# Contextual-position attention: the position logits as 48 more projection columns, units of two tiles of both positions, one section instead of two

## The chip, the cores and the metric

One core of one Trainium2 chip runs the whole program. The metric is the device time of one execution in microseconds (us); lower is better. The kernel before took 4346.16 us, the median of 3 runs (4344.17 to 4351.9).

## The reference, cut to what matters

The program is a chain of six residual blocks on `x` of (2, 1024, 128), in float32: window attention, a mixture of experts, causal attention, the mixture again, then the block below, then a six-layer local attention stack, a linear attention and the stack again. The change is inside the block below. Its "sequence" axis has length S = 2 and its "batch" axis 1024, so each head sees only two positions.

```python
def _L1_attn_a_ref(x, Wq, bq, Wk, bk, Wv, bv, Wo, bo, pos_emb):   # 16 heads of 8
    def _cope(query, attn_logits, pos_emb):
        gates = jax.nn.sigmoid(attn_logits)
        pos = jnp.cumsum(gates[..., ::-1], axis=-1)[..., ::-1]
        pos = jnp.minimum(pos, NPOS_MAX - 1)
        pos_ceil = jnp.ceil(pos).astype(jnp.int32)
        pos_floor = jnp.floor(pos).astype(jnp.int32)
        logits_int = jnp.einsum('hbsd,dn->hbsn', query, pos_emb[0])
        logits_ceil = jnp.take_along_axis(logits_int, pos_ceil, axis=-1)
        logits_floor = jnp.take_along_axis(logits_int, pos_floor, axis=-1)
        w = pos - pos_floor.astype(pos.dtype)
        return logits_ceil * w + logits_floor * (1.0 - w)
    q, k, v = (split_heads(x @ W + b) for W, b in ((Wq, bq), (Wk, bk), (Wv, bv)))
    attn_logits = jnp.einsum('hbsd,hbtd->hbst', q, k) * scale
    attn_logits = attn_logits + _cope(q, attn_logits, pos_emb)
    attn = jax.nn.softmax(attn_logits, axis=-1)
    out = jnp.einsum('hbst,hbtd->hbsd', attn, v)
    return out.transpose(2, 1, 0, 3).reshape(S, B, D_MODEL) @ Wo + bo

x = x + _L1_attn_a_ref(_layernorm(x, axis=-1), ...)
```

With two positions a position index never exceeds 2, so only the columns 0, 1 and 2 of `pos_emb` are needed.

## The kernel before

`X` lies on the chip as 16 tiles of 128 rows by 128 features; tiles 0 to 7 are the first position, 8 to 15 the second. The block runs between two all-engine barriers (`fence`). For each of four groups of four tiles of one position, VectorE normalises, TensorE transposes and projects to 384 columns (Q, K, V), and VectorE adds the bias out of PSUM. As tile i of the second position lies in another group than tile i of the first, the products of Q and K begin only when all four groups are projected. VectorE then makes the four dot products of all tiles, the three position logits (six products of Q with a table row, each reduced by head), the softmax over two positions and the weighted values. After a barrier in the middle of the block TensorE transposes and projects the result, GpSimd adds the output bias to `X`, and VectorE adds the projection.

Of the kernel before, what the change touches and what calls it, by code (L numbers as in the profile page):

```python
# [9 lines left out]
ALU = mybir.AluOpType  # L10
# [43 lines left out]
def build(nc, t, out):  # L54
    ctx = ExitStack()
    with ctx:
# [3 lines left out]
        def signals(names):  # L60
            made = [ctx.enter_context(nc.semaphore(n)) for n in names.split()]
            every.extend(made)
            return made
# [41 lines left out]
        def se(name, *shape):  # L105
            return first.enter_context(nc.sbuf_tensor(name, list(shape), F32))
# [7 lines left out]
        c_w, c_bqkv = se("c_w", P, 3 * D), se("c_bqkv", P, 3 * D)  # L114
        c_wo, c_bo, c_pos = se("c_wo", P, D), se("c_bo", P, D), se("c_pos_rows", P, DH, 3)
# [18 lines left out]
        def group(src, g):  # L134
            return src[:, 4 * g:4 * g + 4, :]
# [28 lines left out]
        def load_early():  # L164
# [14 lines left out]
            pairs += [(c_pos[:, d, :], t["c_pos"][0, d:d + 1, 0:3].to_broadcast([P, 3])) for d in range(DH)]  # L179
# [582 lines left out]
        def causal_attention():  # L762
# [156 lines left out]
        proj_mm, qkv_out, tanh_in, tanh_out, logit_out, prob_out, wo_mm, wo_out, bias_in = signals(  # L919
            "c_proj_mm c_qkv_out c_tanh_in c_tanh_out c_logit_out c_prob_out c_wo_mm c_wo_out c_bias_in")  # L920
# [6 lines left out]

        def cope_attention():
            with ExitStack() as own:
                def sl(name, *shape):  # L930
                    return own.enter_context(nc.sbuf_tensor("c_" + name, list(shape), F32))
                w, bqkv, wo, bo, pos_rows = c_w, c_bqkv, c_wo, c_bo, c_pos
                qkv = sl("qkv", P, NT, 3 * D)
                prod, prod2 = sl("prod", P, TB, D), sl("prod2", P, TB, D)
                dots = sl("dots", P, 2, 2, P)
                tab = sl("tab", P, 2, 3, P)
                gates = sl("gates", P, 2, 2, P)
                w1, w2 = sl("w1", P, 2, 2, P), sl("w2", P, 2, 2, P)
                d1, d2 = sl("d1", P, 2, P), sl("d2", P, 2, P)
                mx = sl("mx", P, 2, P)  # L940
                att = sl("att", P, NT, D)

                def part(s, n):
                    return qkv[:, TB * s:TB * (s + 1), n * D:(n + 1) * D]

                def pe():
                    for g in range(NG):
                        norm_turn(g, xn4[:, g % 2, :, :])
                        te.wait_ge(xT_out, g + 1)
                        if g >= 1:  # L950
                            te.wait_ge(qkv_out, g)
                        for j in range(4):
                            m = te.matmul(PS[:, 1 + j, 0:3 * D], xT4[:, g % 2, j * P:(j + 1) * P], w[:, :], start=True, stop=True)
                        m.then_inc(proj_mm)

                def act():
                    for g in range(NG):
                        ac.wait_ge(turn_mm, g + 1)
                        if g >= 2:
                            ac.wait_ge(proj_mm, g - 1)  # L960
                        ac.copy(xT4[:, g % 2, :], PS[:, 7 * (g % 2), :]).then_inc(xT_out)
                    ac.wait_ge(tanh_in, 1)
                    ac.activation(gates[:, :, :, :], dots[:, :, :, :], ACT.Tanh, scale=float(DH) ** -0.5 / 2).then_inc(tanh_out)
                    ac.wait_ge(logit_out, 1)
                    ac.activation(dots[:, :, :, :], dots[:, :, :, :], ACT.Exp).then_inc(prob_out)

                def dve():
                    scale, two = float(DH) ** -0.5, [P, 2, 2, P]

                    def then(m):  # L970
                        V.step(m)
                        V.wait()

                    norm_stats(0, X)
                    for g in range(NG):
                        if g < NG - 1:
                            norm_stats(g + 1, X)
                        norm_apply(g, X, xn4[:, g % 2, :, :])
                        ve.wait_ge(proj_mm, g + 1)
                        ve.tensor_tensor(group(qkv, g), PS[:, 1:5, 0:3 * D], over(bqkv[:, :], 1, [P, 4, 3 * D]), ALU.add).then_inc(qkv_out)  # L980
                    ve.wait_ge(qkv_out, NG)
                    for s in range(2):
                        for k in range(2):
                            then(ve.tensor_tensor(prod[:, :, :], part(s, 0), part(k, 1), ALU.mult))
                            then(ve.tensor_reduce(heads(dots[:, s, k, :]), split(prod[:, :, :]), AX, ALU.add))
                        for n in range(3):
                            pos = pos_rows[:, :, n].unsqueeze(1).unsqueeze(1).to_broadcast(full)
                            then(ve.tensor_tensor(split(prod[:, :, :]), split(part(s, 0)), pos, ALU.mult))
                            m = ve.tensor_reduce(heads(tab[:, s, n, :]), split(prod[:, :, :]), AX, ALU.add)
                            if (s, n) != (1, 2):  # L990
                                then(m)
                    m.then_inc(tanh_in)
# [5 lines left out]
                    ve.tensor_scalar(w2[:, :, :, :], gates[:, :, :, :], 1.0, 0.0, ALU.subtract, ALU.max)  # L998
                    ve.tensor_tensor(d1[:, :, :], tab[:, :, 1, :], tab[:, :, 0, :], ALU.subtract)
                    then(ve.tensor_tensor(d2[:, :, :], tab[:, :, 2, :], tab[:, :, 1, :], ALU.subtract))  # L1000
# [3 lines left out]
                    then(ve.tensor_tensor(w1[:, :, :, :], w1[:, :, :, :], over(tab[:, :, 0, :], 2, two), ALU.add))  # L1004
# [9 lines left out]
                    for s in range(2):  # L1014
                        for k, to in ((0, prod), (1, prod2)):
                            a = over(heads(dots[:, s, k, :]), 3, full)
                            m = ve.tensor_tensor(split(to[:, :, :]), split(part(k, 2)), a, ALU.mult)
                        then(m)
                        then(ve.tensor_tensor(att[:, TB * s:TB * (s + 1), :], prod[:, :, :], prod2[:, :, :], ALU.add))

                def pool():
                    for g in range(NG):
                        norm_root(g)

# [4 lines left out]
                fence()  # L1029

                def pe_out():
                    for g in range(NG):
                        par = g % 2
                        if g >= 2:
                            te.wait_ge(xT_out, g - 1)
                        for j in range(4):
                            m = te.transpose(PS[:, 7 * par, j * P:(j + 1) * P], att[:, 4 * g + j, :], ident[:, :])
                        m.then_inc(turn_mm)
                        te.wait_ge(xT_out, g + 1)
                        if g >= 2:  # L1040
                            te.wait_ge(wo_out, g - 1)
                        for j in range(4):
                            m = te.matmul(PS[:, 1 + par, j * P:(j + 1) * P], xT4[:, par, j * P:(j + 1) * P], wo[:, :], start=True, stop=True)
                        m.then_inc(wo_mm)

                def act_out():
                    for g in range(NG):
                        ac.wait_ge(turn_mm, g + 1)
                        if g >= 2:
                            ac.wait_ge(wo_mm, g - 1)  # L1050
                        ac.copy(xT4[:, g % 2, :], PS[:, 7 * (g % 2), :]).then_inc(xT_out)

                def pool_out():
                    for g in range(NG):
                        gp.tensor_tensor(group(X, g), group(X, g), over(bo[:, :], 1, [P, 4, D]), ALU.add).then_inc(bias_in)

                def dve_out():
                    for g in range(NG):
                        ve.wait_ge(wo_mm, g + 1)
                        ve.wait_ge(bias_in, g + 1)  # L1060
                        ve.tensor_tensor(group(X, g), PS[:, 1 + g % 2, :].rearrange("p (j d) -> p j d", j=4), group(X, g), ALU.add).then_inc(wo_out)

                pe_out()
                act_out()
                pool_out()
                dve_out()
# [811 lines left out]
def tables():  # L1878
# [3 lines left out]
    c["a_headmask"] = (np.arange(P)[:, None] % 32 // A_DH == np.arange(4)[None, :]).astype(f)  # L1882
    c["f_lower"] = (np.arange(E_N)[None, :] < np.arange(E_N)[:, None]).astype(f).reshape(-1)
# [59 lines left out]
```

## Time and profile before

| What | Value |
|---|---|
| Median of 3 runs | 4346.16 us |
| The profiled execution's own time / its span | 4355.26 us / 4354.0 us |
| Mean granted TensorE clock | 0.924 |
| Busy: PE, VectorE, ScalarE, GpSimd | 3861.5, 3055.7, 2565.4, 2642.3 us |
| Window 695 to 719 us: PE / VectorE busy, granted clock | 13.32 / 9.00 us, 0.70 |
| Window 719 to 746 us: PE / VectorE busy, granted clock | 0.00 / 26.03 us, 0.51 |
| Window 746 to 765 us: PE / VectorE busy, granted clock | 0.00 / 17.24 us, 0.50 |
| Window 765 to 785 us: PE / VectorE busy, granted clock | 9.45 / 8.73 us, 0.76 |

The first four lines are of the whole program; the windows are stretches of the block's span, the last one with the start of the next stack in it. A granted clock of 0.5 is the lower of TensorE's two levels (1.2 GHz), 1.0 the upper (2.4 GHz). "Idle <- X" in a row says how long the engine stood still before the instruction, and which instruction released it.

### The profile page before, as it was taken

What the parts mean: (1) busy time and instruction counts of PE and PEld (TensorE: products, weight loads), DVE (VectorE), ACT (ScalarE), POOL (GpSimd) and SP (SyncE); (2) the same over time, 40 slices, a digit from 0 to 9 for tenths busy, and PEclk for the clock granted to TensorE, in tenths of its full rate; (3) what the DMA queues carried; (4) which work ended last, traced back from release to release, by engine and by line L of the source; (5) the groups of instructions that cost most, each with busy time, mean ns of one, the idle gap of its engine ahead of it and who ended that gap; (6) DMA issues with size and microseconds to landing.
All of it is one profiled execution on the core that took longest, in us unless ns stands there. A gap on an engine that the chain in (4) does not pass through costs nothing. (4 is left out here: it accounts for less than half of the span.)

```text
span 4354.0 us, 158762 instructions
## 1 busy us (share of the span) xinstructions
PE 3861.5 (89%) x66864; PEld 2706.7 (62%) x66864; DVE 3055.7 (70%) x6301; ACT 2565.4 (59%) x4921; POOL 2642.3 (61%) x2220
## 2 busy tenths in 40 slices
PE   7988792799999999999999536999999999999996
PEld 5655561466666766667666424666666676666764
DVE  4456576777777778777787357778777777877773
ACT  3335360466767666666676304666666666766764
POOL 2039092676676767667676206766666677767772
PEclk7569896899999999999999757999999999999998
DMA  3000000132333323333333101333333233333222
GB/s 97 1 1 1 1 1 0 43 95 65 93 80 77 88 72 87 82 82 82 77 86 84 38 0 41 87 76 86 78 84 80 74 88 84 78 80 80 67 71 55
DMA packets 303234, 276.83 MB, mean 64 GB/s; under 512 B 158136, under 2 KB 201664, under 8 KB 302528
## 3 DMA queue, kind: packets, MB, share of 16 engines
q1 hardware_dynamic: 302528, 266.68, 24.1%
q8 instruction: 533, 8.73, 0.9%
q14 instruction: 173, 1.42, 0.1%
HBM read 51.58 MB, written 1.05 MB: 12 GB/s over the span
## 5 line engine op out<-in xcount | busy, mean ns | idle before, releaser
L1350 PE MATMUL PS<-l_wqkv,XNT 128*128 128x512 f32 x768 | 392.1, 633 | 0.6 <-issue 0.4
L1344 PE MATMUL PS<-l_wqkv,XNT 128*128 128x512 f32 x768 | 381.1, 619 | 2.5 <-issue 1.5
L1337 PE MATMUL PS<-l_wqkv,XNT 128*128 128x512 f32 x768 | 368.8, 603 | 6.1 <-DVE l_UQ L1619 2.3
L1492 ACT ACTIVATE m_sq<-PS 128x512 f32<-128x512 f32 x384 | 225.9, 595 | 197.4 <-PE PS L1344 160.6
L1492 ACT ACTIVATE l_sq<-PS 128x512 f32<-128x512 f32 x384 | 226.0, 595 | 197.3 <-PE PS L1344 160.4
L1758 POOL TENSOR_TENSOR l_Pm<-l_Pm,l_rs 128x1024 f32<-128x1024 f32 x96 | 182.8, 1904 | 237.1 <-DVE l_rs L1629 237.1
L1758 POOL TENSOR_TENSOR m_Pm<-m_Pm,m_rs 128x1024 f32<-128x1024 f32 x96 | 182.8, 1904 | 233.2 <-DVE m_rs L1629 233.2
L1647 DVE TENSOR_TENSOR XN<-PS,XN 128x128 f32<-128x128 f32 x192 | 56.1, 292 | 281.4 <-PE PS L1396 281.4
L1616 DVE TENSOR_TENSOR l_QR<-PS,l_rot 128x512 f32<-128x512 f32 x192 | 131.7, 686 | 164.8 <-ACT l_sq L1492 158.5
L1616 DVE TENSOR_TENSOR m_QR<-PS,l_rot 128x512 f32<-128x512 f32 x192 | 131.7, 686 | 164.2 <-ACT m_sq L1492 158.0
L1753 POOL TENSOR_TENSOR m_QR<-m_QR,m_UQ 128x1024 f32<-128x1024 f32 x96 | 227.7, 2372 | 19.8 <-DVE m_UQ L1619 19.8
L1753 POOL TENSOR_TENSOR l_QR<-l_QR,l_UQ 128x1024 f32<-128x1024 f32 x96 | 227.7, 2372 | 19.5 <-DVE l_UQ L1619 19.5
L212 POOL TENSOR_TENSOR rstd<-rstd,minus_half 128x4 f32<-128x4 f32 x40 | 41.7, 1044 | 307.2 <-DVE rstd L208 307.2
L1753 POOL TENSOR_TENSOR m_KR<-m_KR,m_UK 128x1024 f32<-128x1024 f32 x96 | 226.8, 2363 | 0.2 <-DVE m_UK L1619 0.2
L1753 POOL TENSOR_TENSOR l_KR<-l_KR,l_UK 128x1024 f32<-128x1024 f32 x96 | 226.7, 2362 | 0.2 <-DVE l_UK L1619 0.2
L1634 DVE TENSOR_REDUCE l_sums<-l_sq 128x16 f32<-128x1024 f32 x192 | 219.1, 1182 | 0.0
L1634 DVE TENSOR_REDUCE m_sums<-m_sq 128x16 f32<-128x1024 f32 x192 | 219.1, 1182 | 0.0
L1366 PEld LDWEIGHTS PS<-m_V,m_pT 64*32 64x32 f32 x12288 | 131.6, 106 | 126.6 <-issue 66.5
L1366 PEld LDWEIGHTS PS<-l_V,l_pT 64*32 64x32 f32 x12288 | 132.2, 106 | 123.2 <-issue 70.8
L1350 PEld LDWEIGHTS PS<-l_wqkv,XNT 128*128 128x128 f32 x768 | 133.5, 194 | 116.8 <-issue 100.0
L1344 PEld LDWEIGHTS PS<-l_wqkv,XNT 128*128 128x128 f32 x768 | 130.9, 190 | 115.6 <-issue 96.1
L1366 PE MATMUL PS<-m_V,m_pT 64*32 64x64 f32 x12288 | 153.1, 227 | 49.4 <-DMA m_V<-m_Vt 35.5
(363 smaller groups left out, 11342.7 us busy)
## 6 DMA issues: line engine op xcount, KB each, us to landing
l_V<-l_Vt SPq DMA_DIRECT2D x576, 128.0 KB
m_V<-m_Vt SPq DMA_DIRECT2D x576, 128.0 KB
l_V<-l_Vt SPq DMA_DIRECT2D x384, 64.0 KB
m_V<-m_Vt SPq DMA_DIRECT2D x384, 64.0 KB
l_wqkv<-l_wqkv_dram SPq DMA_DIRECT2D x144, 128.0 KB, 2.4
l_rot<-l_rot_dram SPq DMA_DIRECT2D x48, 256.0 KB, 3.9
l_wo<-l_wo_dram SPq DMA_DIRECT2D x24, 256.0 KB, 3.5
l_w<-l_w_dram SPq DMA_DIRECT2D x12, 341.0 KB
```

The lines of the kernel that those rows point to most:

```text
L212: gp.tensor_tensor(rstd[:, g % 2, :], rstd[:, g % 2, :], minus_half[:, 0:4], ALU.pow).then_inc(rstd_out)
L1337: te.matmul(PS[:, b, :], tile_T(n), weights(n, b * 512, (b + 1) * 512), start=True, stop=True).then_inc(q_pr)
L1344: te.matmul(PS[:, 2 + b, :], tile_T(n), weights(n, INNER + b * 512, INNER + (b + 1) * 512), start=True, stop=True).then_inc(k_pr)
L1350: m = te.matmul(PS[:, r, :], tile_T(n), wv, start=True, stop=True)
L1366: m = te.matmul(PS[LW * w:LW * (w + 1), 6 + r, c * LD:(c + 1) * LD], pT[64 * r:64 * r + 64, c, LW * w:LW * (w + 1)], V2[64 * r:64 * r + 64 ...
L1492: ac.activation(sq[:, c, b * 512:(b + 1) * 512], PS[:, 2 * c + b, :], ACT.Square).then_inc(sq_out)
L1616: ve.tensor_tensor(R[:, n % 2, heads, :], src, over(rot[:, par, 2 * c, i, :], 1, [P, 8, LD]), ALU.mult)
L1634: ve.tensor_reduce(sums2[:, c * LH:(c + 1) * LH, 0], sq[:, c, :].rearrange("p (h d) -> p h d", d=LD), AX, ALU.add).then_inc(ssr_out)
L1647: ve.tensor_tensor(Y[:, i, :], PS[:, 5, 0:D], Y[:, i, :], ALU.add).then_inc(y_add)
L1753: gp.tensor_tensor(R[:, n % 2, :, :], R[:, n % 2, :, :], U[:, :, :], ALU.add).then_inc((aq_out, ak_out)[c])
L1758: gp.tensor_tensor(pm, pm, over(rs[:, :], 2, [P, 16, 2 * LW]), ALU.mult).then_inc(pn_out)
```

## The change

The block is rewritten as one section. A table of 48 columns (16 heads by 3 positions) is built once from `wq` and the position rows, and appended to the projection weights and to the bias, so that each projection has 432 columns. The four units are now two tiles of the first position with the same two tiles of the second, so the dot products of a unit follow its own projection. LayerNorm's statistics of all 16 tiles come first, and ScalarE applies them. The middle barrier is gone; the output bias is a matmul with one row of ones into PSUM. The arithmetic of the gates and the softmax on VectorE stays one pass over all tiles.

```diff
-            pairs += [(c_pos[:, d, :], t["c_pos"][0, d:d + 1, 0:3].to_broadcast([P, 3])) for d in range(DH)]
+            pairs += [(c_pos[h * DH:(h + 1) * DH, :], t["c_pos"][0, :, 0:3]) for h in range(H)]
+            pairs += [(c_head[:, :], t["c_head"]), (c_bq[:, :], column("c_bq"))]
...
+                def tile(u, j):
+                    return TB * (j // 2) + 2 * u + j % 2
...
                 def pe():
-                    for g in range(NG):
-                        norm_turn(g, xn4[:, g % 2, :, :])
-                        te.wait_ge(xT_out, g + 1)
-                        if g >= 1:
-                            te.wait_ge(qkv_out, g)
+                    te.transpose(PS[:, 7, 0:P], w[:, 0:D], ident[:, :]).then_inc(cwT_mm)
+                    te.wait_ge(cwT_out, 1)
+                    te.wait_ge(cE_out, 1)
+                    table = E[:, :, :].rearrange("p n h -> p (n h)")
+                    te.matmul(PS[:, 7, P:P + 3 * H], wqT[:, :], table, start=True, stop=True)
+                    te.matmul(PS[:, 7, 2 * P:2 * P + 3 * H], c_bq[:, 0:1].to_broadcast([P, P]), table, start=True, stop=True).then_inc(ctab_mm)
+                    for u in range(NG):
+                        te.wait_ge(cxn_out, u + 1)
+                        if u:
+                            te.wait_ge(cxT_out, u)
                         for j in range(4):
-                            m = te.matmul(PS[:, 1 + j, 0:3 * D], xT4[:, g % 2, j * P:(j + 1) * P], w[:, :], start=True, stop=True)
-                        m.then_inc(proj_mm)
+                            m = te.transpose(PS[:, 0, j * P:(j + 1) * P], xn[:, u, j, :], ident[:, :])
+                        m.then_inc(cxT_mm)
+                        te.wait_ge(cxT_out, u + 1)
+                        if u:
+                            te.wait_ge(cqkv_out, u)
+                        else:
+                            te.wait_ge(ctab_out, 2)
+                        for j in range(4):
+                            m = te.matmul(PS[:, 1 + j, 0:C_N], xT[:, j * P:(j + 1) * P], w[:, :], start=True, stop=True)
+                        m.then_inc(cproj_mm)
+                    te.wait_ge(cready, 1)
+                    for u in range(NG):
+                        te.wait_ge(catt_out, u + 1)
+                        if u:
+                            te.wait_ge(caT_out, u)
+                        for j in range(4):
+                            m = te.transpose(PS[:, 5, j * P:(j + 1) * P], att[:, u, j, :], ident[:, :])
+                        m.then_inc(caT_mm)
+                        te.wait_ge(caT_out, u + 1)
+                        if u:
+                            te.wait_ge(cx_out, u)
+                        te.matmul(PS[:, 6, :], ones[0:1, :], over(bo[0:1, :], 1, [1, 4, D]), start=True, stop=False, skip_group_check=True)
+                        for j in range(4):
+                            m = te.matmul(PS[:, 6, j * D:(j + 1) * D], aT[:, j * P:(j + 1) * P], wo[:, :], start=False, stop=True, skip_group_check=True)
+                        m.then_inc(co_mm)
...
                 def act():
...
+                    for u in range(NG):
+                        for j in range(4):
+                            n = tile(u, j)
+                            m = ac.activation(xn[:, u, j, :], X[:, n, :], ACT.Identity, scale=root[:, n:n + 1], bias=shift[:, n:n + 1])
+                        m.then_inc(cxn_out)
+                        ac.wait_ge(cxT_mm, u + 1)
+                        if u:
+                            ac.wait_ge(cproj_mm, u)
+                        ac.copy(xT[:, :], PS[:, 0, :]).then_inc(cxT_out)
...
                 def dve():
+                    def products(u):
+                        ve.wait_ge(cproj_mm, u + 1)
+                        ve.tensor_tensor(qkv[:, u, :, :], PS[:, 1:5, 0:C_N], over(bqkv[:, :], 1, [P, 4, C_N]), ALU.add).then_inc(cqkv_out)
+                        ve.wait_ge(cqkv_out, u + 1)
+                        keys = qkv[:, u, :, D:2 * D].rearrange("p (k i) d -> p k i d", k=2)
+                        for s in range(2):
+                            q = over(qkv[:, u, 2 * s:2 * s + 2, 0:D], 1, [P, 2, 2, D])
+                            m = ve.tensor_tensor(prod[:, s, :, :].rearrange("p k (i d) -> p k i d", i=2), keys, q, ALU.mult)
+                        then(m)
+                        return ve.tensor_reduce(dots[:, u, :, :]..., prod[:, :, :, :]..., AX, ALU.add)
+                    def weigh(u):
+                        for s in range(2):
+                            for k in range(2):
+                                weight = over(dots[:, u, k, 2 * H * s:2 * H * (s + 1)].rearrange("p (i h) -> p i h", i=2), 3, [P, 2, H, DH])
+                                m = ve.tensor_tensor(prod[:, s, k, :]..., qkv[:, u, 2 * k:2 * k + 2, 2 * D:3 * D]..., weight, ALU.mult)
+                        then(m)
+                        ve.tensor_tensor(att[:, u, :, :]..., prod[:, :, 0, :], prod[:, :, 1, :], ALU.add).then_inc(catt_out)
+                        ve.wait_ge(catt_out, u + 1)
+                    def put_out(u):
+                        ve.wait_ge(co_mm, u + 1)
+                        ve.tensor_tensor(unit(X, u), PS[:, 6, :]..., unit(X, u), ALU.add).then_inc(cx_out)
...
-                        for n in range(3):
-                            pos = pos_rows[:, :, n].unsqueeze(1).unsqueeze(1).to_broadcast(full)
-                            then(ve.tensor_tensor(split(prod[:, :, :]), split(part(s, 0)), pos, ALU.mult))
-                            m = ve.tensor_reduce(heads(tab[:, s, n, :]), split(prod[:, :, :]), AX, ALU.add)
...
+                    for u in range(NG):
+                        m = products(u)
...
+                    ve.tensor_tensor(rows(d1[:, :, :]), table(1), table(0), ALU.subtract)
+                    V.step(ve.tensor_tensor(rows(d2[:, :, :]), table(2), table(1), ALU.subtract))
                     ve.wait_ge(tanh_out, 1)
...
+                    for u in range(NG):
+                        weigh(u)
+                        if u >= 2:
+                            put_out(u - 2)
+                    for u in (NG - 2, NG - 1):
+                        put_out(u)
...
-                fence()
-
-                def pe_out():
...
-                def pool_out():
-                    for g in range(NG):
-                        gp.tensor_tensor(group(X, g), group(X, g), over(bo[:, :], 1, [P, 4, D]), ALU.add).then_inc(bias_in)
...
```

## Rows read from the trace of the kernel before

**Rows 1.** Timeline of the projection: start us, us, engine, line, tiles [idle before <- releaser]
```profile
685.05 1.76 DVE L980 TENSOR_TENSOR c_qkv<-PS,c_bqkv 128x1536 f32<-128x1536 f32 x1 [7.37 <-PE PS L953]
...
691.08 5.20 PE L953 MATMUL PS<-c_w,xT 128*128 128x384 f32 x8 [0.68 <-ACT xT L961]
...
696.32 1.76 DVE L980 TENSOR_TENSOR c_qkv<-PS,c_bqkv 128x1536 f32<-128x1536 f32 x1 [7.09 <-PE PS L953]
```

**Rows 2.** Groups of instructions, 690 to 785 us: busy us, mean ns | idle before
```profile
L988 DVE TENSOR_TENSOR c_prod<-c_qkv,c_pos_rows 128x1024 f32<-128x1024 f32 x6 | 9.3, 1542 | 0.2
L989 DVE TENSOR_REDUCE c_tab<-c_prod 128x128 f32<-128x1024 f32 x6 | 7.3, 1220 | 0.2
...
L984 DVE TENSOR_TENSOR c_prod<-c_qkv 128x1024 f32<-128x1024 f32 x4 | 4.9, 1225 | 0.1
```

**Rows 3.** Timeline of the output projection, its first and last turn
```profile
767.73 2.08 PE L1043 MATMUL PS<-c_wo,xT 128*128 128x128 f32 x8 [0.68 <-ACT xT L1051]
...
777.07 0.69 DVE L1061 TENSOR_TENSOR X<-PS,X 128x512 f32<-128x512 f32 x1 [1.58 <-PE PS L1043]
```

More of the change, by code:

```diff
@@ L113, in build @@
         b_wqk, b_wov, b_future = se("b_wqk", P, D), se("b_wov", P, D), se("b_future", P, P)
-        c_w, c_bqkv = se("c_w", P, 3 * D), se("c_bqkv", P, 3 * D)
-        c_wo, c_bo, c_pos = se("c_wo", P, D), se("c_bo", P, D), se("c_pos_rows", P, DH, 3)
+        C_N = 3 * D + 3 * H
+        c_w, c_bqkv, c_head, c_bq = se("c_w", P, C_N), se("c_bqkv", P, C_N), se("c_head", P, H), se("c_bq", P, 1)
+        c_wo, c_bo, c_pos = se("c_wo", P, D), se("c_bo", P, D), se("c_pos", P, 3)
         def fence():
@@ L918, in build @@
         full = [P, TB, H, DH]
-        proj_mm, qkv_out, tanh_in, tanh_out, logit_out, prob_out, wo_mm, wo_out, bias_in = signals(
-            "c_proj_mm c_qkv_out c_tanh_in c_tanh_out c_logit_out c_prob_out c_wo_mm c_wo_out c_bias_in")
         def split(ap):
@@ L926, in heads @@
             return ap.rearrange("p (i h) -> p i h", h=H)
+        cvar_out, croot_out, cshift_out, cready, cE_out, cwT_mm, cwT_out, ctab_mm, ctab_out = signals(
+            "c_var_out c_root_out c_shift_out c_ready c_E_out c_wT_mm c_wT_out c_tab_mm c_tab_out")
+        cxn_out, cxT_mm, cxT_out, cproj_mm, cqkv_out = signals("c_xn_out c_xT_mm c_xT_out c_proj_mm c_qkv_out")
+        tanh_in, tanh_out, logit_out, prob_out, catt_out, caT_mm, caT_out, co_mm, cx_out = signals(
+            "c_tanh_in c_tanh_out c_logit_out c_prob_out c_att_out c_aT_mm c_aT_out c_o_mm c_x_out")
         def cope_attention():
@@ L931, in sl @@
                     return own.enter_context(nc.sbuf_tensor("c_" + name, list(shape), F32))
[L932 to L944, printed above, removed]
-                def pe():
-                    for g in range(NG):
-                        norm_turn(g, xn4[:, g % 2, :, :])
-                        te.wait_ge(xT_out, g + 1)
-                        if g >= 1:
-                            te.wait_ge(qkv_out, g)
-                        for j in range(4):
-                            m = te.matmul(PS[:, 1 + j, 0:3 * D], xT4[:, g % 2, j * P:(j + 1) * P], w[:, :], start=True, stop=True)
-                        m.then_inc(proj_mm)
@@ L956, in act @@
-                def act():
-                    for g in range(NG):
[L958 to L961, printed above, removed]
+                w, bqkv, wo, bo = c_w, c_bqkv, c_wo, c_bo
+                ones, wqT, E = sl("ones", P, P), sl("wqT", P, P), sl("E", P, 3, H)
+                st, mv = sl("st", P, NT, 6), sl("mv", P, NT, 2)
@@ new lines, in cope_attention @@
+                root, shift = sl("root", P, NT), sl("shift", P, NT)
+                xn, att = sl("xn", P, NG, 4, D), sl("att", P, NG, 4, D)
+                xT, aT = sl("xT", P, 4 * P), sl("aT", P, 4 * P)
+                qkv = sl("qkv", P, NG, 4, C_N)
+                prod = sl("prod", P, 2, 2, 2 * D)
+                J = 4 * H
+                dots, gates, w1, w2 = (sl(n, P, NG, 2, J) for n in ("dots", "gates", "w1", "w2"))
+                d1, d2, mx = (sl(n, P, NG, J) for n in ("d1", "d2", "mx"))
@@ new lines, in tile, with unit, then @@
+                def tile(u, j):
+                    return TB * (j // 2) + 2 * u + j % 2
+                def unit(src, u):
+                    return src[:, :, :].rearrange("p (s i) d -> p s i d", s=2)[:, :, 2 * u:2 * u + 2, :]
+                def then(m):
+                    V.step(m)
+                    V.wait()
+                def pe():
+                    te.transpose(PS[:, 7, 0:P], w[:, 0:D], ident[:, :]).then_inc(cwT_mm)
[8 more added lines that the diff above has]
+                            te.wait_ge(cxT_out, u)
+                        for j in range(4):
+                            m = te.transpose(PS[:, 0, j * P:(j + 1) * P], xn[:, u, j, :], ident[:, :])
[23 more added lines that the diff above has]
+                        m.then_inc(co_mm)
@@ new lines, in act @@
+                def act():
+                    ac.wait_ge(cwT_mm, 1)
+                    ac.copy(wqT[:, :], PS[:, 7, 0:P]).then_inc(cwT_out)
+                    ac.wait_ge(ctab_mm, 1)
+                    ac.copy(w[:, 3 * D:], PS[:, 7, P:P + 3 * H]).then_inc(ctab_out)
+                    ac.copy(bqkv[:, 3 * D:], PS[:, 7, 2 * P:2 * P + 3 * H]).then_inc(ctab_out)
+                    ac.wait_ge(cshift_out, 1)
+                    for u in range(NG):
[7 more added lines that the diff above has]
+                        ac.copy(xT[:, :], PS[:, 0, :]).then_inc(cxT_out)
@@ L965, in act @@
                     ac.activation(dots[:, :, :, :], dots[:, :, :, :], ACT.Exp).then_inc(prob_out)
-                def dve():
[L968 to L985, printed above, removed]
-                        for n in range(3):
-                            pos = pos_rows[:, :, n].unsqueeze(1).unsqueeze(1).to_broadcast(full)
-                            then(ve.tensor_tensor(split(prod[:, :, :]), split(part(s, 0)), pos, ALU.mult))
-                            m = ve.tensor_reduce(heads(tab[:, s, n, :]), split(prod[:, :, :]), AX, ALU.add)
-                            if (s, n) != (1, 2):
-                                then(m)
-                    m.then_inc(tanh_in)
@@ new lines, in act, with table, rows @@
+                    for u in range(NG):
+                        ac.wait_ge(caT_mm, u + 1)
+                        if u:
+                            ac.wait_ge(co_mm, u)
+                        ac.copy(aT[:, :], PS[:, 5, :]).then_inc(caT_out)
+                def dve():
+                    scale, two = float(DH) ** -0.5, [P, NG, 2, J]
+                    def table(n):
+                        at = 3 * D + n * H
+                        return qkv[:, :, :, at:at + H]
+                    def rows(ap):
+                        return ap.rearrange("p u (j h) -> p u j h", h=H)
+                    def products(u):
[7 more added lines that the diff above has]
+                        then(m)
+                        return ve.tensor_reduce(dots[:, u, :, :].rearrange("p k (s j) -> p s k j", s=2),
+                                                prod[:, :, :, :].rearrange("p s k (j d) -> p s k j d", d=DH), AX, ALU.add)
+                    def weigh(u):
+                        for s in range(2):
+                            for k in range(2):
+                                weight = over(dots[:, u, k, 2 * H * s:2 * H * (s + 1)].rearrange("p (i h) -> p i h", i=2), 3, [P, 2, H, DH])
+                                m = ve.tensor_tensor(prod[:, s, k, :].rearrange("p (i h d) -> p i h d", i=2, h=H),
+                                                     qkv[:, u, 2 * k:2 * k + 2, 2 * D:3 * D].rearrange("p i (h d) -> p i h d", h=H), weight, ALU.mult)
+                        then(m)
+                        ve.tensor_tensor(att[:, u, :, :].rearrange("p (s i) d -> p s (i d)", s=2), prod[:, :, 0, :], prod[:, :, 1, :], ALU.add).then_inc(catt_out)
+                        ve.wait_ge(catt_out, u + 1)
+                    def put_out(u):
+                        ve.wait_ge(co_mm, u + 1)
+                        ve.tensor_tensor(unit(X, u), PS[:, 6, :].rearrange("p (s i d) -> p s i d", s=2, i=2), unit(X, u), ALU.add).then_inc(cx_out)
+                    for n in range(NT):
+                        m = ve.bn_stats(st[:, n, :], X[:, n, :])
+                    then(m)
+                    for n in range(NT):
+                        m = ve.bn_aggr(mv[:, n, :], st[:, n, :])
+                    then(m)
+                    ve.tensor_scalar(root[:, :], mv[:, :, 1], EPS, None, ALU.add).then_inc(cvar_out)
+                    ve.wait_ge(croot_out, 1)
+                    ve.scalar_tensor_tensor(shift[:, :], mv[:, :, 0], -1.0, root[:, :], ALU.mult, ALU.mult).then_inc(cshift_out)
+                    ve.wait_ge(ctab_out, 2)
+                    for u in range(NG):
+                        m = products(u)
+                        if u < NG - 1:
+                            V.step(m)
+                        else:
+                            m.then_inc(tanh_in)
+                    ve.tensor_tensor(rows(d1[:, :, :]), table(1), table(0), ALU.subtract)
+                    V.step(ve.tensor_tensor(rows(d2[:, :, :]), table(2), table(1), ALU.subtract))
@@ L997, in dve @@
                     ve.tensor_scalar(w1[:, :, :, :], gates[:, :, :, :], 1.0, None, ALU.min)
-                    ve.tensor_scalar(w2[:, :, :, :], gates[:, :, :, :], 1.0, 0.0, ALU.subtract, ALU.max)
-                    ve.tensor_tensor(d1[:, :, :], tab[:, :, 1, :], tab[:, :, 0, :], ALU.subtract)
-                    then(ve.tensor_tensor(d2[:, :, :], tab[:, :, 2, :], tab[:, :, 1, :], ALU.subtract))
+                    then(ve.tensor_scalar(w2[:, :, :, :], gates[:, :, :, :], 1.0, 0.0, ALU.subtract, ALU.max))
                     ve.tensor_tensor(w1[:, :, :, :], w1[:, :, :, :], over(d1[:, :, :], 2, two), ALU.mult)
@@ L1003, in dve @@
                     then(ve.tensor_tensor(w1[:, :, :, :], w1[:, :, :, :], w2[:, :, :, :], ALU.add))
-                    then(ve.tensor_tensor(w1[:, :, :, :], w1[:, :, :, :], over(tab[:, :, 0, :], 2, two), ALU.add))
+                    for k in range(2):
+                        m = ve.tensor_tensor(rows(w1[:, :, k, :]), rows(w1[:, :, k, :]), table(0), ALU.add)
+                    then(m)
                     then(ve.scalar_tensor_tensor(dots[:, :, :, :].rearrange("p a b c -> p (a b c)"),
@@ L1013, in dve @@
                     then(ve.tensor_tensor(dots[:, :, :, :], dots[:, :, :, :], over(mx[:, :, :], 2, two), ALU.mult))
[L1014 to L1019, printed above, removed]
+                    for u in range(NG):
+                        weigh(u)
[3 more added lines that the diff above has]
+                        put_out(u)
                 def pool():
-                    for g in range(NG):
-                        norm_root(g)
+                    gp.memset(ones[:, :], 1.0).then_inc(cready)
+                    gp.tensor_tensor(E[:, :, :], over(c_pos[:, :], 2, [P, 3, H]), over(c_head[:, :], 1, [P, 3, H]), ALU.mult).then_inc(cE_out)
+                    gp.wait_ge(cvar_out, 1)
+                    gp.tensor_tensor(root[:, :], root[:, :], minus_half[:, 0:NT], ALU.pow).then_inc(croot_out)
                 pe()
@@ L1028, in cope_attention @@
                 pool()
-                fence()
-                def pe_out():
[L1032 to L1051, printed above, removed]
-                def pool_out():
-                    for g in range(NG):
-                        gp.tensor_tensor(group(X, g), group(X, g), over(bo[:, :], 1, [P, 4, D]), ALU.add).then_inc(bias_in)
[L1057 to L1066, printed above, removed]
                 fence()
@@ L1882, in tables @@
     c["a_headmask"] = (np.arange(P)[:, None] % 32 // A_DH == np.arange(4)[None, :]).astype(f)
+    c["c_head"] = (np.arange(P)[:, None] // DH == np.arange(H)[None, :]).astype(f)
     c["f_lower"] = (np.arange(E_N)[None, :] < np.arange(E_N)[:, None]).astype(f).reshape(-1)
```

## The prediction

> The block stands alone between barriers, so what its chain loses the program loses. By an estimate from the first turn it begins near 674 us; it ends at 777.8 us [rows 3], about 104 us. Four serial turns of 11.3 us project, VectorE idling 7 us in each while PE works at the lower clock [rows 1]; then VectorE alone is the limit.
>
> Removed outright: the six table products and their reductions, 9.3 + 7.3 us [rows 2]. The dot products (4.9 us and as much for their reductions [rows 2]) move into VectorE's idle time of the turns; only the last unit's 2.6 us stay exposed, so 7 us go.
>
> The projection: 432 columns cost 5.20 x 432/384 = 5.85 us, the bias add 2.0 us [rows 1], and the next transposes and copy hide behind that add, so a turn is about 8.0 us at the lower clock. But all statistics come first, so the first matmul starts some 9.5 us in rather than 6. Four turns end at 41.5 us against 44.6: 3 us gained.
>
> The gates and softmax lose about 0.5 us. At the end, weighing costs VectorE 2.4 us a unit instead of 7.3 us in all. The output chain starts after the first unit, with no barrier (1.1 us), but each unit gains a bias matmul of 512 columns, as long as the 2.08 us of the four projections at the lower clock or a little less [rows 3], and the single PSUM bank makes it serial. About 19 us instead of 20.3: 1.5 us.
>
> Sum: 16.6 + 7 + 3 + 0.5 + 1.5 = 28.6 us. Denser PE work may raise the clock in the turns, worth up to 7 us more; a clock that stays low at the end costs up to 5.
>
> The strongest way to no gain: the two stacks behind, some 3500 us, run 1% longer because their clock or their transfers fall differently, which gives 4352 us.
>
> I predict 4317 us, range 4306 to 4327; chances 0.92 faster by over 0.2%, 0.05 within 0.2%, 0.03 slower.

## The result, and the profile after

| | before | after |
|---|---|---|
| Median of 4 runs | 4345.16 us (4340.42 to 4351.9) | 4310.38 us (4306.75 to 4319.36) |
| Ratio after / before | | 0.9923, 95% interval 0.9908 to 0.9938 |
| Profiled execution's own time / span | 4355.26 / 4354.0 us | 4319.36 / 4318.1 us |

The kernel is 34.8 us faster, by the interval 27 to 40 us. Of the page of the changed kernel, the span and the busy times (name, busy us, share of the span, number of instructions):

```profile
span 4318.1 us, 158793 instructions
...
PE 3865.0 (90%) x66877; PEld 2709.7 (63%) x66877; DVE 3035.7 (70%) x6290; ACT 2572.8 (60%) x4940; POOL 2636.5 (61%) x2215
```

VectorE's busy time fell by 20.0 us (3055.7 to 3035.7), TensorE's rose by 3.5 us; the span fell by 35.9 us, more than either. So waits went as well as work.

The timelines of both executions place the difference. The block is taken from its first LayerNorm statistics to the first statistics of the stack behind it. It took 105.1 us before (673.76 to 778.83) and 70.8 us after (672.29 to 743.10): 34.3 us. What comes behind the block took 3575.2 and 3575.0 us, what comes ahead of it 673.8 and 672.3 us. So 34.3 of the 35.9 us lie in the block, and they divide so (each boundary is the start or end of a timeline row):

| Part of the block, us | before | after | gain |
|---|---|---|---|
| A. start to first projection matmul | 5.8 | 11.3 | -5.6 |
| B. from there to the end of the last bias add | 39.1 | 23.0 | 16.1 |
| C. from there to the tanh | 27.1 | 2.6 | 24.5 |
| D. tanh to the first weighted value | 11.8 | 11.2 | 0.6 |
| E. from there to the stack's first statistics | 21.3 | 22.7 | -1.4 |

In the kernel before, the last bias add ends part B and the tanh ends part C. A row gives start us, duration us, engine, line, tiles [idle before it <- releaser]:

```profile
716.88 1.76 DVE L980 TENSOR_TENSOR c_qkv<-PS,c_bqkv 128x1536 f32<-128x1536 f32 x1 [7.01 <-PE PS L953]
...
745.72 0.63 ACT L963 ACTIVATE c_gates<-c_dots 128x512 f32<-128x512 f32 x1 [34.05 <-DVE c_tab L989]
```

The timeline of the changed kernel, parts A to C; [rows 1] show the same projection before:

```profile
676.98 2.91 POOL L1113 TENSOR_TENSOR c_root<-c_root,minus_half 128x16 f32<-128x16 f32 x1 [4.29 <-DVE c_root L1069]
...
680.13 1.65 ACT L1011 ACTIVATE c_xn<-X,c_shift,c_root 128x128 f32<-128x128 f32 x4 [5.61 <-DVE c_shift L1071]
...
683.62 5.06 PE L983 MATMUL PS<-c_w,c_xT 128*128 128x432 f32 x8 [0.67 <-ACT c_xT L1016]
...
688.79 1.96 DVE L1039 TENSOR_TENSOR c_qkv<-PS,c_bqkv 128x1728 f32<-128x1728 f32 x1 [8.69 <-PE PS L983]
...
690.89 3.14 PE L983 MATMUL PS<-c_w,c_xT 128*128 128x432 f32 x8 [1.77 <-DVE c_qkv L1039]
...
694.07 1.96 DVE L1039 TENSOR_TENSOR c_qkv<-PS,c_bqkv 128x1728 f32<-128x1728 f32 x1 [0.74 <-PE PS L983]
...
704.63 1.96 DVE L1039 TENSOR_TENSOR c_qkv<-PS,c_bqkv 128x1728 f32<-128x1728 f32 x1 [0.74 <-PE PS L983]
...
709.20 0.63 ACT L1018 ACTIVATE c_gates<-c_dots 128x512 f32<-128x512 f32 x1 [8.83 <-DVE c_dots L1046]
```

Against [rows 1] a turn, bias add to bias add, is 694.07 - 688.79 = 5.28 us instead of 11.27 (the later two turns before took 10.78 and 9.78). VectorE idles 0.74 us before its add where it idled 7.09, and 432 columns take 3.14 us where 384 took 5.20: TensorE runs at the upper level of its clock. The six table products and reductions of [rows 2] are gone, and nothing but the last unit's products stands between the last add and the tanh.

How long TensorE stood still in a turn before shows in the transposes that follow each bias add (two of the three):

```profile
689.29 1.12 PE L237 MATMUL PS<-ident,xn 128*128 128x128 f32 x4 [4.28 <-DVE xn L221]
...
709.93 1.12 PE L237 MATMUL PS<-ident,xn 128*128 128x128 f32 x4 [2.87 <-DVE xn L221]
```

How the level moved shows in slices of 2 us of both projections (columns: window, its length, busy us of PE, PEld, DVE, ACT, POOL with counts, the granted clock as PEclk, DMA share, GB/s). First the kernel before, a turn's end and the next one's start:

```profile
682.00:684.00 2.00, 2.00 (x4) 1.01 (x3) 0.00 (x0) 0.00 (x0) 0.00 (x0) 0.50 0.00 0
684.00:686.00 2.00, 1.01 (x2) 0.00 (x0) 0.95 (x1) 0.00 (x0) 0.00 (x0) 0.59 0.00 0
686.00:688.00 2.00, 0.00 (x0) 0.00 (x0) 1.97 (x9) 0.00 (x0) 0.00 (x0) 1.00 0.00 0
688.00:690.00 2.00, 0.71 (x4) 0.71 (x4) 1.20 (x6) 0.00 (x0) 1.04 (x1) 0.76 0.00 0
690.00:692.00 2.00, 1.32 (x4) 0.62 (x4) 0.00 (x0) 0.58 (x1) 0.00 (x0) 0.50 0.00 0
692.00:694.00 2.00, 2.00 (x5) 1.09 (x4) 0.00 (x0) 0.00 (x0) 0.00 (x0) 0.50 0.00 0
```

Then the changed kernel, from its first turn on:

```profile
685.00:687.00 2.00, 2.00 (x4) 1.01 (x3) 0.00 (x0) 0.11 (x1) 0.00 (x0) 0.50 0.00 0
687.00:689.00 2.00, 2.00 (x8) 0.93 (x7) 0.21 (x1) 0.00 (x0) 0.00 (x0) 0.88 0.00 0
689.00:691.00 2.00, 0.23 (x3) 0.14 (x2) 1.97 (x2) 1.85 (x5) 0.00 (x0) 1.00 0.00 0
691.00:693.00 2.00, 2.00 (x6) 1.11 (x7) 1.97 (x3) 0.28 (x1) 0.00 (x0) 1.00 0.00 0
693.00:695.00 2.00, 1.47 (x7) 0.69 (x5) 1.26 (x2) 0.50 (x2) 0.00 (x0) 1.00 0.00 0
```

Before, the granted clock did rise in each turn, but only as the matmuls ended: it stood at 1.00 from 686 to 688 us, while TensorE was idle and VectorE made the statistics and normalised, and was back at 0.50 when the next matmuls came. After, it rose within the first burst, the pauses for the bias add that followed were under 2 us (1.77 us in the row at 690.89), and it stayed at 1.00 until after the last matmul of the projection.

Part E of the changed kernel, the output turns; [rows 3] are the first and the last of them before:

```profile
724.51 2.07 PE L996 MATMUL PS<-c_bo,c_ones 1*128 1x512 f32 x2 [0.67 <-ACT c_aT L1025]
...
726.50 2.08 PE L998 MATMUL PS<-c_wo,c_aT 128*128 128x128 f32 x8
...
728.37 1.06 PE L991 MATMUL PS<-ident,c_att 128*128 128x128 f32 x4
...
730.11 2.07 PE L996 MATMUL PS<-c_bo,c_ones 1*128 1x512 f32 x2 [0.68 <-ACT c_aT L1025]
...
735.71 1.12 PE L996 MATMUL PS<-c_bo,c_ones 1*128 1x512 f32 x2 [0.67 <-ACT c_aT L1025]
...
741.27 0.69 DVE L1061 TENSOR_TENSOR X<-PS,X 128x512 f32<-128x512 f32 x1 [2.63 <-PE PS L998]
```

Two turns of 5.6 us run at the lower level and two of 3.3 us at the upper one. Each holds a bias matmul, 2.07 or 1.12 us long, which takes as long as the four projections behind it.

### The profile page after: what moved, and what is told of

Its sections match the earlier page's. It is cut to its first block and busy times, and to the rows that moved or that the text cites. A ratio compares the mean times of both kernels' runs of the same rounds, so it can differ in the third digit from the quotient of the medians.

```text
span 4318.1 us, 158793 instructions
## 1 busy us (share of the span) xinstructions
PE 3865.0 (90%) x66877; PEld 2709.7 (63%) x66877; DVE 3035.7 (70%) x6290; ACT 2572.8 (60%) x4940; POOL 2636.5 (61%) x2215
## 5 line engine op out<-in xcount | busy, mean ns | idle before, releaser
L1804 POOL TENSOR_TENSOR m_QR<-m_QR,m_UQ 128x1024 f32<-128x1024 f32 x96 | 227.8, 2373 | 19.6 <-DVE m_UQ L1670 19.6
L1401 PEld LDWEIGHTS PS<-l_wqkv,XNT 128*128 128x128 f32 x768 | 133.7, 194 | 117.3 <-issue 100.5
L1395 PEld LDWEIGHTS PS<-l_wqkv,XNT 128*128 128x128 f32 x768 | 131.1, 190 | 114.9 <-issue 95.3
L1388 PEld LDWEIGHTS PS<-l_wqkv,XNT 128*128 128x128 f32 x768 | 133.3, 194 | 102.4 <-issue 102.3
```

What stands on the lines that cost most here:

```text
L1388: te.matmul(PS[:, b, :], tile_T(n), weights(n, b * 512, (b + 1) * 512), start=True, stop=True).then_inc(q_pr)
L1395: te.matmul(PS[:, 2 + b, :], tile_T(n), weights(n, INNER + b * 512, INNER + (b + 1) * 512), start=True, stop=True).then_inc(k_pr)
L1401: m = te.matmul(PS[:, r, :], tile_T(n), wv, start=True, stop=True)
L1804: gp.tensor_tensor(R[:, n % 2, :, :], R[:, n % 2, :, :], U[:, :, :], ALU.add).then_inc((aq_out, ak_out)[c])
```

## The experiments

Each run is read by its block, in the parts A to E of the table above, as what comes behind the block took 3557 to 3575 us in these executions and hides differences of a few microseconds. Each line of the table is one profiled execution. A ratio below is taken to the kernel before as measured beside that run: 4348.28 us, and 4352.76 us for the last experiment.

| Run | A | B | C | D | E | block |
|---|---|---|---|---|---|---|
| kernel before | 5.8 | 39.1 | 27.1 | 11.8 | 21.3 | 105.1 |
| changed kernel | 11.3 | 23.0 | 2.6 | 11.2 | 22.7 | 70.8 |
| tables on VectorE | 11.3 | 21.0 | 19.6 | 11.2 | 24.9 | 88.1 |
| dot products late | 11.3 | 23.3 | 10.4 | 11.2 | 26.8 | 83.1 |
| normalised in the turns | 10.6 | 38.2 | 2.6 | 11.2 | 24.9 | 87.6 |
| bias on GpSimd | 11.3 | 23.8 | 2.6 | 11.2 | 17.8 | 66.9 |
| before, normalised ahead | 11.3 | 21.2 | 27.1 | 11.8 | 24.9 | 96.3 |

### The position logits on VectorE again

The changed kernel, edited so:

```diff
-                            m = te.matmul(PS[:, 1 + j, 0:C_N], xT[...], w[:, :], start=True, stop=True)
+                            m = te.matmul(PS[:, 1 + j, 0:3 * D], xT[...], w[:, 0:3 * D], start=True, stop=True)
...
+                    for half in range(2):
+                        for n in range(3):
+                            at = 3 * D + n * H
+                            pos = c_rows[:, :, n].unsqueeze(1).unsqueeze(1).to_broadcast(full)
+                            then(ve.tensor_tensor(pr, flat8[:, 8 * half:8 * half + 8, 0:D]..., pos, ALU.mult))
+                            m = ve.tensor_reduce(flat8[:, 8 * half:8 * half + 8, at:at + H], pr, AX, ALU.add)
```

> The changed kernel, but the three position logits of all tiles are made by VectorE again (six products with a table row and six reductions, after the last unit's dot products), the projection is 384 columns again and the table is not built. The block, from the first LayerNorm statistics to those of the stack behind, took 105.1 us before and 70.8 us after. Theory A (these instructions lay wholly on the path, and what the 48 columns cost in their place is small): the six pairs come back at 16.6 us, the narrower projection and bias add give back about 0.5 us a turn, so the block takes about 85.5 us and the kernel about 4325 us. Rival B (the gain is the denser turns and the missing barrier, and the work of the tables could have gone into idle time of VectorE): the block stays under 76 us and the kernel under 4316 us.

Measured: median 4331.14 us, 0.9961 of the kernel before (0.9948 to 0.9975), block 88.1 us. The timeline, first and last of the six pairs and the tanh behind them:

```profile
708.04 1.54 DVE L1070 TENSOR_TENSOR c_prod<-c_qkv,c_rows 128x1024 f32<-128x1024 f32 x1
...
723.76 1.22 DVE L1071 TENSOR_REDUCE c_qkv<-c_prod 128x128 f32<-128x1024 f32 x1
725.02 0.63 ACT L1007 ACTIVATE c_gates<-c_dots 128x512 f32<-128x512 f32 x1 [25.24 <-DVE c_qkv L1071]
```

From 708.04 to 725.02 us they take 17.0 us, on the path in full; part B gives 2.0 us back for the narrower projection. The block is 2.6 us longer than theory A said, mostly because the output turns had the lower level once more often (three times of four, part E 2.3 us longer). Rival B falls. So the 48 columns are not free either: in the changed kernel they cost 2.0 us of part B and save 17.0 us of part C.

### The dot products after the last unit

```diff
                     for u in range(NG):
-                        m = products(u)
+                        products(u)
+                    ve.wait_ge(cqkv_out, NG)
+                    for u in range(NG):
+                        m = dot_products(u)
```

> The changed kernel, but the dot products of all four units are made after the last bias add instead of each behind its own. Theory A (in the turns they ran in VectorE's idle time and cost nothing): three units' products, 2.5 us each, come onto the path, the turns stay 5.28 us, and the block takes 78.3 us against 70.8. Rival B (they also lengthen the turns, as VectorE is busy 4.5 of 5.3 us there): the turns get shorter and the block takes 75 us or less.

Measured: one run, 4328.91 us, block 83.1 us. Part C grows by 7.8 us (10.4 for 2.6) and the turns stay as they were: the timeline of the later bias adds still has them 5.28 us apart.

```profile
695.64 1.96 DVE L1039 TENSOR_TENSOR c_qkv<-PS,c_bqkv 128x1728 f32<-128x1728 f32 x1 [3.32 <-PE PS L983]
...
700.92 1.96 DVE L1039 TENSOR_TENSOR c_qkv<-PS,c_bqkv 128x1728 f32<-128x1728 f32 x1 [3.32 <-PE PS L983]
```

VectorE now idles 3.32 us in each turn where it idled 0.74. Theory A holds for the part that it is about: in the turns the products were free. The block came out 4.8 us above its figure; 4.1 us of that are again part E, where all four output turns ran at the lower level.

### Normalising inside the turns

```diff
-                            m = ac.activation(xn[:, u, j, :], X[:, n, :], ACT.Identity, scale=root[...], bias=shift[...])
...
+                    def normalise(u):
+                        for j in range(4):
+                            n = tile(u, j)
+                            m = ve.tensor_scalar(xn[:, u, j, :], X[:, n, :], mv[:, n, 0:1], root[:, n:n + 1], ALU.subtract, ALU.mult)
+                        m.then_inc(cxn_out)
...
                         ve.tensor_tensor(qkv[:, u, :, :], PS[:, 1:5, 0:C_N], ..., ALU.add).then_inc(cqkv_out)
+                        if u < NG - 1:
+                            normalise(u + 1)
```

> The changed kernel, but VectorE normalises the next unit behind each bias add, as before, where ScalarE did it ahead of time; the statistics still come first. TensorE waits some 1.1 us longer in each turn. Theory A (the turns are short because TensorE's pauses in them are short, which keeps the granted clock at the upper level): the clock falls back to or stays at the lower level for most turns, a turn takes about 10.8 us, and the block takes 80 to 87 us. Rival B (the clock rose for another reason, such as the small matmuls of the table at the start or the wider projection): the clock still rises after the first turn, a turn takes 7.5 us at the upper level, and the block takes about 77 us.

Measured: median 4337.14 us, 0.9973 of the kernel before (0.996 to 0.9986), block 87.6 us, part B 38.2 us against 23.0. The timeline shows the turn's pause and its two long pieces, and the slices from the end of one turn to the next one's matmuls show the clock:

```profile
702.04 1.12 PE L975 MATMUL PS<-ident,c_xn 128*128 128x128 f32 x4 [3.07 <-DVE c_xn L1035]
...
703.83 5.37 PE L983 MATMUL PS<-c_w,c_xT 128*128 128x432 f32 x8 [0.68 <-ACT c_xT L1011]
...
709.23 1.96 DVE L1040 TENSOR_TENSOR c_qkv<-PS,c_bqkv 128x1728 f32<-128x1728 f32 x1 [4.80 <-PE PS L983]
```

```profile
697.00:699.00 2.00, 1.96 (x4) 0.53 (x2) 0.00 (x1) 0.00 (x0) 0.00 (x0) 0.74 0.00 0
699.00:701.00 2.00, 0.00 (x0) 0.00 (x0) 2.00 (x2) 0.00 (x0) 0.00 (x0) 1.00 0.00 0
701.00:703.00 2.00, 0.96 (x4) 0.71 (x4) 2.00 (x6) 0.00 (x0) 0.00 (x0) 0.62 0.00 0
703.00:705.00 2.00, 1.32 (x3) 0.79 (x3) 1.40 (x2) 0.58 (x1) 0.00 (x0) 0.50 0.00 0
```

It is the pattern of the kernel before: the upper level comes as the matmuls end, stands over the pause, and is gone when they start again. With a pause of about 3 us a turn takes 10.2 us, against 5.28 us with pauses under 2 us. The rival's 7.5 us did not come, though the table's small matmuls and the wide projection were all there. Theory A holds; the block is 0.6 us above its range, with a part E 2.3 us longer than in the changed kernel.

### The output bias on GpSimd

```diff
-                        te.matmul(PS[:, 6, :], ones[0:1, :], over(bo[0:1, :], 1, [1, 4, D]), start=True, stop=False, ...)
...
+                    for u in range(NG):
+                        gp.wait_ge(cxn_out, u + 1)
+                        gp.tensor_tensor(unit(X, u), unit(X, u), over(bo...), ALU.add).then_inc(cbias_in)
```

> The changed kernel, but the output bias is added to X by GpSimd while the projections run, instead of by a matmul with a row of ones in each output turn. Theory A (the bias matmuls are on the path of the output turns, 2.07 us in two of them and 1.12 us in the other two): the output part, from the first weighted value to the stack behind, falls from 22.7 to about 16.3 us and the block from 70.8 to about 64.4 us. Rival B (with less TensorE work the clock stays at the lower level for more of the output turns): one or two turns stay at the lower level longer, and only 3 to 4 us come back.

Measured: one run, 4304.31 us, block 66.9 us, part E 17.8 us against 22.7. So 3.9 us of the block came back, which is the figure of rival B, and its reason was there: three of the four output turns ran at the lower level, two in the changed kernel. The price that theory A gives the matmul shows too. Compared with the two runs above that also had three such turns and kept the bias matmul, 24.9 us, part E is 7.1 us shorter. The additions on GpSimd were not free either. Timeline of the second turn; the third row is the same pair of VectorE products in the fourth turn, without GpSimd beside it:

```profile
692.30 2.39 DVE L1043 TENSOR_TENSOR c_prod<-c_qkv 128x512 f32<-128x512 f32 x2
...
692.88 1.27 POOL L1115 TENSOR_TENSOR X<-X,c_bo 128x512 f32<-128x512 f32 x1 [5.27 <-ACT c_xn L1010]
...
703.37 1.29 DVE L1043 TENSOR_TENSOR c_prod<-c_qkv 128x512 f32<-128x512 f32 x2
```

Two pairs took 2.39 and 2.37 us for 1.29, two turns grew from 5.28 to 5.6 and 5.5 us, and part B by 0.9 us, 0.5 us of it in these turns.

### One part alone on the kernel before

The kernel before, with the statistics first and ScalarE normalising ahead of the turns; tile order, table products, barrier and output untouched:

```diff
-                        norm_apply(g, X, xn4[:, g % 2, :, :])
...
+                            m = ac.activation(xn[:, g, j, :], X[:, n, :], ACT.Identity, scale=root[:, n:n + 1], bias=shift[:, n:n + 1])
```

> The kernel before, with one part of the change alone: the statistics of all 16 tiles come first and ScalarE normalises each group ahead of its turn. Groups of one position, the products after the last group, the table products on VectorE, the barrier and the output part stay as before. In the kernel before, the first projection matmul comes 5.8 us into the block, and from there to the end of the last bias add it takes 39.1 us. Theory A (short pauses of TensorE alone bring the upper level, whatever the order of the tiles): the first matmul comes 11.3 us into the block, the clock rises in or just after the first turn as in the changed kernel, later turns take 4.8 us, and this stretch takes about 21 us, so the block falls by some 12 us, from 105.1 to 93 us, and the kernel to about 4335 us. Rival B (the rise needed something else of the change, such as the small matmuls of the table ahead of it or VectorE's products in the turns): the clock stays at the lower level, a turn takes 7.1 us or more, the stretch takes 29 us or more, and the block falls by 4 us or less.

Measured: median 4344.84 us, 0.9981 of the kernel before (4352.76 us beside it, so 7.9 us less; 0.9965 to 0.9998), block 96.3 us. Parts A and B came as theory A said, 11.3 and 21.2 us: the timeline has the matmuls of the later turns at the upper level.

```profile
692.27 2.82 PE L963 MATMUL PS<-c_w,c_xT 128*128 128x384 f32 x8 [1.50 <-DVE c_qkv L1000]
...
697.03 2.82 PE L963 MATMUL PS<-c_w,c_xT 128*128 128x384 f32 x8 [1.50 <-DVE c_qkv L1000]
```

So the 12.3 us of parts A and B need neither the new tile order nor the table. Part E, the very instructions of the kernel before, took 24.9 us instead of 21.3, all four turns now at the lower level; that is why the block fell by 8.8 us and not by 12.

## Why the prediction was nearly right, and which steps missed

The kernel was forecast at 4317 us, about 29 us faster, within 4306 to 4327; it took 4310.38 us, 34.8 us faster. The main cause of the gain is the stretch in which VectorE worked alone between the last projection and the tanh: it fell from 27.1 to 2.6 us, 24.5 of the 34.3 us that the block of this attention lost in the traces (105.1 to 70.8 us). Of these about 17 us are the products and reductions with the position rows, and 7 to 8 us the dot products. The second cause is the projection with its start, 44.9 to 34.3 us, through TensorE's clock.

- **The table products (16.6 us forecast, right).** The forecast took the six products and six reductions of Q with the position rows as wholly on the path. Put back alone into the changed kernel they took 17.0 us there. The block took 17.3 us more: the projection without the 48 columns gave 2.0 us back, and the output part took 2.3 us more at the lower clock. So the net worth of the 48 columns was about 15 us; what they cost in the projection the forecast had in its turns.
- **The dot products (7 us forecast, right).** They were to vanish into VectorE's idle time of the turns. Made after the last unit again, and nothing else changed, they cost 7.8 us and left the turns at 5.28 us.
- **The turns at the lower clock (3 us forecast for the start and the four turns, 10.6 us measured): the step that missed most.** The forecast costed a turn at 8.0 us with TensorE at the lower of its two levels, and named a rise of the clock as worth up to 7 us more, without counting it. The rise came. After the first burst the granted clock stood at 1.00, 432 columns took 3.14 us, and a turn 5.28 us. What kept it up is that the units are normalised ahead of the turns, so that TensorE's pauses are short. Before, TensorE waited 2.9 to 4.3 us in a turn for the bias add, the statistics and the normalising on VectorE, and the granted clock stood at 1.00 in the pause and at 0.50 in nearly all of the matmuls. With VectorE's normalising put back into the turns of the changed kernel, alone, the pause was 3.1 us instead of 1.7 to 1.8, a turn took 10.2 us, and the stretch from the first projection matmul to the last bias add 38.2 us instead of 23.0. With all statistics first and ScalarE normalising ahead of the turns, alone, put into the kernel before, the same stretch fell from 39.1 to 21.2 us, with pauses of 1.5 us. Both runs also move the transposes, which come behind the pause where VectorE normalises and ahead of it where ScalarE does; what each of the two, length and place, is worth alone is not shown. The forecast also read all four turns before as 11.3 us, where the later ones took 10.8 and 9.8 us; its sum used the measured end of the fourth and is not touched by that. The page "TensorE: Matmul & The Clock Gate" of the Trainium skill, section "Loop structure matters more than you think", says that a VectorE copy out of PSUM does no harm to the clock where the next matmuls follow immediately, and that a long wait for a DMA between matmuls costs the upper level. The traces agree with the first, as a pause under 2 us for the bias add left the clock at 1.00, and show the like of the second for waits on VectorE, as one of 2.9 to 4.3 us lost it.
- **The start (9.5 us forecast, 11.3 us measured).** Normalising ahead makes the first matmul wait for all 16 tiles' statistics; that was foreseen, but the power of 16 columns on GpSimd took 2.91 us where one of 4 columns took 1.04, and ScalarE took 1.65 us for four tiles where VectorE had taken 1.11.
- **The gates and the softmax (0.5 us forecast, 0.6 us measured).** Right.
- **The output part (1.5 us gain forecast, 1.4 us lost).** The forecast counted with about 19 us for it and named a clock that stays low at the end as a risk of up to 5 us, without counting it. Two of four turns stayed at the lower level, 5.6 us each, and the bias matmul took 2.07 us in those and 1.12 in the others. With the bias added by GpSimd instead, the part took 17.8 us, less than the 21.3 us before the change. That run had three turns at the lower level; against two variants that kept the matmul and had three as well, 24.9 us, the bias matmuls' share was 7.1 us. How much of the 1.4 us is chance is open: the unchanged output part of the kernel before took 21.3 us in one kernel, with one turn at the lower level, and 24.9 us in another, with four.

The strongest way to no gain, stacks behind the block that run 1% longer, did not come: they took 3575.2 us before and 3575.0 us after. The misses were of both signs, 7.6 us too little for the turns with their start and 2.9 us too much for the output. That they partly cancelled is luck: without the second, the kernel would have taken about 4307.5 us by this account, near the lower end of the range.

Not tried: the middle barrier put back alone. The trace before has 1.1 us between its two sides, and nothing here isolates what it cost beyond that.

## What to carry to other kernels

Before an instruction is costed at the clock level that it has now, look where in the cycle the level changes: a granted clock of 1.00 over TensorE's pauses and 0.50 over its matmuls means that the pause is paid twice. Here 1.1 us of VectorE's work moved out of each pause made the matmuls of a turn 3.1 us long instead of 5.4. Work on an engine that alone holds the chain is worth its full time, and the same work in its idle time of a pipelined loop cost nothing here. So moving the unit boundaries until the data of one unit suffice for the next step can be worth as much as deleting the work: 7.8 us here for the dot products of three units. A bias folded into a TensorE chain as a matmul with one row is not free: with 512 columns it took as long as the four projections behind it. On GpSimd, which had time, it was cheaper by 3.9 us of the block, in one run.

## What the runs showed of the hardware

- The same output instructions differed by up to 4.1 us through the clock alone: with the changed kernel's output part, two, three or four of its four turns ran at the lower level, and the part took 22.7, 24.9 and 26.8 us. How many was not foreseen by any forecast here: after 18.2 us of idle TensorE it was two in one kernel and three in another. The page "TensorE: Matmul & The Clock Gate" of the Trainium skill, section "What's actually happening", calls the point of the rise variable from run to run. The traces fit that, though they are of kernels that differ ahead of this part.
- GpSimd's addition with two inputs in SBUF (1.27 us) held up VectorE's product of the same kind: the product that met it took 1.78 us instead of 0.69. The page "SBUF — State Buffer" of the Trainium skill, section "Who interferes with whom", states that a VectorE instruction with two SBUF inputs and a GpSimd instruction that reads SBUF exclude each other; the trace agrees.
- GpSimd's power took 1.04 us for 4 columns and 2.91 us for 16. So gathering four small calls into one took less in sum, 2.9 for 4.2 us, but lengthened the wait for the first result by 1.9 us.
